# Between two expert layers: the first half's chain ahead of the second combine, gathers and scatters in two groups

**Trace summary.** One profiled execution on the slowest core, in us unless ns is written; L12 is line 12 of the kernel. 1 busy time (PEld: TensorE's weight loads), 2 busy tenths in 40 slices (PEclk: granted clock), 3 DMA queues, 4 the chain that ended last, 5 costly groups with the idle time before them and its releaser, 6 DMA issues.

```text
span 762.0 us, 13194 instructions
## 1 busy us (share of the span) xinstructions
PE 551.9 (72%) x3830; PEld 472.1 (62%) x3845; DVE 356.6 (47%) x1306; ACT 240.0 (31%) x615; POOL 306.9 (40%) x415
## 2 busy tenths in 40 slices
PE   4998439999742535999864169959980599999930
PEld 2676319999632534989522147737770599999930
DVE  6788830001509745001249948887787022222232
ACT  1453005555310101655310023425420233333310
POOL 6000277648360162969450000000005777457634
PEclk9998559999955555999985569969965599999985
DMA  9930013324210010444110070030001122122222
GB/s 281 301 119 2 14 59 93 92 76 107 80 49 0 10 54 27 123 113 128 49 38 2 16 219 1 0 111 1 1 1 38 53 77 70 43 57 73 59 65 62
DMA packets 74485, 52.65 MB, mean 69 GB/s; under 512 B 9339, under 2 KB 67620, under 8 KB 74285
## 3 DMA queue, kind: packets, MB, share of 16 engines
q1 hardware_dynamic: 68301, 39.58, 18.0%
q0 software_dynamic: 6144, 12.60, 5.9%
HBM read 32.71 MB, written 19.43 MB: 68 GB/s over the span
## 4 chain that ended last, share of the span: by engine, by line
PE 53%; DVE 19%; issue 17%; another core or an unknown queue 4%; POOL 4%; DMA 2%; SPq 1%; ACT 1%; POOLq 0%; DVEq 0%; ACTq 0%
PE bank L1612 21%; PE bank L1626 14%; PE bank L1445 5%; PE bank L1600 2%; POOL XNR L553 2%; PE bank L1533 2%; PE bank L1502 2%; DVE XNR L804 2%; DVE stats L780 1%; POOL YG L553 1%; PE bank L1522 1%; PE bank L1565 1%; DVE X L1002 1%; DVE minus_half_vyy L798 1%
## 5 line engine op out<-in xcount | busy, mean ns | idle before, releaser
L539 POOL DMA_INDIRECT xs<-XNR,slot_i x96 | 94.2, 981 | 264.8 <-DVE slot_i L962 243.4
L1612 PE MATMUL bank<-xT,wcur 128*128 128x128 f32 x1288 | 179.7, 285 | 1.2 <-issue 0.4
L1612 PEld LDWEIGHTS bank<-xT,wcur 128*128 128x128 f32 x1288 | 164.3, 198 | 5.7 <-issue 2.1
L987 DVE TENSOR_TENSOR hT<-gb,bank 128x512 f32<-128x512 f32 x46 | 31.7, 688 | 109.0 <-ACT gb L647 109.0
L1002 DVE SCALAR_TENSOR_TENSOR X<-XNR,gates,X 128x128 f32<-128x128 f32 x48 | 14.3, 370 | 133.0 <-DMA XNR<-ys,slot_i 133.0
L571 POOL COPY wcur<-WA 128x512 f32 x92 | 56.4, 616 | 20.9 <-PE bank L1612 18.3
L553 POOL DMA_INDIRECT XNR<-ys,slot_i x48 | 47.1, 982 | 34.9 <-DMA ys<-Y 23.6
L1600 PE MATMUL bank<-ident,xrow 128*128 128x128 f32 x138 | 39.4, 289 | 26.4 <-DMA xrow<-xs 16.0
L647 ACT ACTIVATE hT<-bank 128x512 f32<-128x512 f32 (+1 forms) x92 | 45.1, 491 | 41.1 <-issue 16.4
L553 POOL DMA_INDIRECT YG<-ys,slot_i x48 | 48.1, 1001 | 11.1 <-issue 10.7
L655 ACT ACTIVATE Y<-bank 128x128 f32<-128x128 f32 x138 | 38.3, 278 | 42.2 <-PE bank L1626 30.5
(11 more groups left out here) (311 smaller groups left out, 1044.3 us busy)
## 6 DMA issues: line engine op xcount, KB each, us to landing
xrow<-xs SPq DMA_DIRECT2D x138, 64.0 KB
ys<-Y SPq DMA_DIRECT2D x138, 64.0 KB
WA<-in_fc_dram SPq DMA_DIRECT2D x16, 256.0 KB, 4.4
xs<-zeros SPq DMA_DIRECT2D x2, 1472.0 KB, 10.5
WA<-in_pj_dram SPq DMA_DIRECT2D x8, 256.0 KB, 6.0
WB<-in_fc_dram SPq DMA_DIRECT2D x8, 256.0 KB, 4.6
WB<-in_pj_dram SPq DMA_DIRECT2D x8, 256.0 KB, 6.6
xs<-XNR,slot_i POOLq DMA_INDIRECT x96
```

The lines of the kernel that those rows point to most:

```text
L539: pool.indirect_dma_start(out=xs_dram[g], out_offset=bass.IndirectOffsetOnAxis(ap=slot_i[:, k, t:t + 1], axis=0), in_=XNR[:, t, :], in_off ...
L987: dve.tensor_tensor(hT[s][:, :, :], gb[s % 2][:, :, :], bank[2 + s % 2][:, :].rearrange("p (c t) -> p c t", c=4), ALU.mult).then_inc(ex_mu ...
L1612: ins = pe.matmul(dst, wcur[:, s4, at:at + P], xT[s4 % 2][:, :], start=True, stop=not L["bias"])
```

**Starting point.**

- time, median of 3 runs: 757.04 us (757.03 to 758.2)
- profiled execution, its own time: 763.77 us
- its span: 762.0 us, 13194 instructions
- TensorE busy: 551.9 us (72%)
- VectorE busy: 356.6 us (47%)
- ScalarE busy: 240.0 us (31%)
- GpSimd busy: 306.9 us (40%)
- last slot of the first expert layer ends on TensorE: at 203.2 us of the span
- first transpose of the second expert layer: at 298.6 us

**Task.**

```python
x = x + _L0_ffn_ref(_layernorm(x, axis=-1), ...)            # 8 experts, 2 for each token
x = x + _L1_xattn_ref(_layernorm(x, axis=-1), ctx, ctx, ...)
x = x + _L1_ffn_ref(_layernorm(x, axis=-1), ...)            # 8 experts, 2 for each token

def _L1_xattn_ref(query, key, value, Wq, bq, Wk, bk, Wv, bv):
    q, k, v = query @ Wq.T + bq, key @ Wk.T + bk, value @ Wv.T + bv     # 32 keys a batch
    probs = softmax(q @ k.T / sqrt(128))
    return probs @ v

def _L1_ffn_ref(x, Wr, br, W1, b1, W2, b2):
    topk_w, topk_idx = top_k(x @ Wr + br, 2)
    gate = softmax(topk_w), at topk_idx
    h = relu(x @ W1[e] + b1[e]); y = h @ W2[e] + b2[e]
    return sum over e of gate[e] * y[e]

# third block's feed-forward, prepared ahead: a ternary weight and a convolution of 3 taps
def weight_quant(w):
    scale = 1.0 / clip(mean(abs(w)), 1e-05)
    return clip(round(w * scale), -1, 1) / scale
```

**Patch.** On GpSimd, the 16 gathers of half 1 are cut in two groups of 8: those into XNR as before, those into YG only when the attention values of half 0 are made (`a1_o`). The 16 scatters of half 0 for the second layer are cut too: the first 8 when routed, the other 8 when the attention values of half 1 are made. On VectorE, the weight sums go into the softmax of half 0, the ternary weights behind it; half 0's attention is added and normalised ahead of the combine of half 1; that combine is split in its two choices, one ahead of `choices`, one between `choices` and `places` (the router cut in three); half 1 is normalised by itself. The taps go behind the attention values of half 0, on both engines. The means of the weights go to another PSUM bank.

```diff
@@ GpSimd, experts
-                scatter(GROUPS * layer, 0, MOVES)
+                scatter(GROUPS * layer, 0, GT)
+                if layer == 1:
+
+                    pool.wait_ge(a1_o, B)
+                scatter(GROUPS * layer, GT, MOVES)
@@ GpSimd, after experts(0)
-            gather(1, 0, MOVES)
+            gather(1, 0, GT)
+            pool.wait_ge(a1_o, GB)
+            gather(1, GT, MOVES)
@@ ScalarE
                 evac_xt(3, batches)
+                router(1 * GROUPS + g)
                 if g == 0:
                     evac_xt(2, range(GB, B))
-                router(1 * GROUPS + g)
@@ VectorE: router(layer, g) is cut into choices, places and shares
+            def router(layer, g):
+                choices(layer, g)
+                places(layer, g)
+                shares(layer, g)
@@ VectorE
+            def combine_one(m, k):
+                g = m % GROUPS
+                src = (XNR[:, g * GT:(g + 1) * GT, :], YG[g][:, :, :])[k]
+                dve.wait_ge(gathered[g][k], 16 * GT * (m // GROUPS + 1))
+                for j in range(GT):
+                    t = g * GT + j
+                    ins = dve.scalar_tensor_tensor(out=X[:, t, :], in0=src[:, j, :], scalar=gates[:, k, t:t + 1],
+                                                   in1=X[:, t, :], op0=ALU.mult, op1=ALU.add)
+                if k < TOPK - 1:
+                    link(ins)
+                else:
+                    ins.then_inc(combined, 1)
+                    dve.wait_ge(combined, m + 1)
...
@@ VectorE, attention1_softmax
                 if g == 0:
-
-                    ternary_weights()
+                    weight_sums()
@@ VectorE, ternary_weights (its last four lines, the taps, become weight_taps)
-                dve.tensor_scalar(mean, bank[0][:, GT * K:GT * K + 2], 1.0 / (D * F2), 1e-5, ALU.mult, ALU.max).then_inc(fs_read, 1)
+                dve.tensor_scalar(mean, bank[6][:, 0:2], 1.0 / (D * F2), 1e-5, ALU.mult, ALU.max).then_inc(fs_read, 1)
...
+            def weight_taps():
@@ VectorE, order of the stretch
             combine(0)
             layer_norm(half(0), XN0, xn_ready)
-            weight_sums()
             attention1_softmax(0)
-            combine(1)
+            ternary_weights()
             attention1_add(0)
-
-            layer_norm(everything, XNR[:, :, :], xn_ready)
-            router(1, 0)
+            layer_norm(half(0), XN0, xn_ready)
+            combine_one(1, 0)
+            weight_taps()
+            choices(1, 0)
+            combine_one(1, 1)
+            places(1, 0)
+            layer_norm(half(1), XN1, xn_ready)
+            shares(1, 0)
             attention1_softmax(1)
             attention1_add(1)
             layer_norm(half(1), XN1, xn_ready)
@@ TensorE, means
                 pe.wait_ge(fs_sum, 1)
-                pe.matmul(bank[0][:, GT * K:GT * K + 2], ones_f[:, :], wmean[:, 0, 0:2], start=True, stop=True).then_inc(fs_mm, 1)
+                pe.wait_ge(ex_y, SLOTS)
+                pe.matmul(bank[6][:, 0:2], ones_f[:, :], wmean[:, 0, 0:2], start=True, stop=True).then_inc(fs_mm, 1)
@@ TensorE, order of the stretch
             experts(0, [UP0], DOWN0)
+            transposes(2, range(GB))
+            attention1_scores(2, 0)
+            means()
+            attention1_values(0)
             taps()
-            pe.wait_ge(s1_evac, 2)
-            transposes(2, range(GB))
-            means()
-            attention1_scores(2, 0)
-            attention1_values(0)
             logits(3, 0, gate1)
+            ranks(1, 0)
             transposes(2, range(GB, B))
-            ranks(1, 0)
             attention1_scores(2, 1)
```

More of the change, by code:

```diff
@@ L909, in attention, with choices @@
                 ln_scale(half(1), XNR[:, GT:TILES, :], xn_ready)
-            def router(layer, g):
+            def choices(layer, g):
                 r = layer * GROUPS + g
                 flat = [P, GT, E]
-                half_tiles = slice(g * GT, (g + 1) * GT)
                 dve.wait_ge(lg_mm, r + 1)
@@ L945, in router, with places @@
                 dve.tensor_tensor(de[:, :], m2[:, :], m1[:, :], ALU.subtract).then_inc(dl_ready, 1)
+            def places(layer, g):
+                r = layer * GROUPS + g
+                flat = [P, GT, E]
+                half_tiles = slice(g * GT, (g + 1) * GT)
                 dve.wait_ge(rank_mm, r + 1)
@@ L970, in router, with shares @@
                 dve.wait_ge(experts_known, r + 1)
+            def shares(layer, g):
+                r = layer * GROUPS + g
+                half_tiles = slice(g * GT, (g + 1) * GT)
                 dve.wait_ge(ex_ready, r + 1)
@@ L994, in products @@
                     multiply(t, t % RING)
-            def combine(m):
[L997 to L1008, removed]
+            def combine_one(m, k):
[11 more added lines that the diff above has]
+                    dve.wait_ge(combined, m + 1)
+            def combine(m):
+                for k in range(TOPK):
+                    combine_one(m, k)
             def setup1():
```

**Predicted.** A chain of small steps, mostly VectorE's, was taken as the bound: start 13.7 us sooner, part given back by the longer chain, net 3 us, or 10 without the wait. Between them, 5 us off: 752 us, range 745.5 to 758.5.

**Outcome.** Faster: a run takes 1.7% less time than it did.

The changed kernel took 744.69 us in the median of 4 runs (744.28 to 745.4), beside 757.37 us for the kernel before (757.03 to 758.2): ratio 0.9832, 95% interval 0.9815 to 0.9849. That is 12.7 us faster. I had forecast 752 us with a range that ended at 745.5.

A forecast was written before the change was run, and what follows sets the result against it.

The forecast's parts named there:

- The earlier start: Half 0's norm on VectorE begins at about 227.2 us instead of 240.89, 13.7 us sooner, the "remote" wait ending at 217.2.
- the case without the wait: VectorE's "remote" wait before half 0's softmax isn't met at all: norm 8 us sooner again, 10 us off the time.
- 3 and 8: Net 3 us gained if VectorE still meets the wait; half 0's norm 8 us sooner again if it does not.
- the case with the wait: VectorE still waits before half 0's softmax, behind 8 gathers, until 217.2 us: net 3 us gained.
- The longer chain: From half 0's norm to half 1's softmax, now more serial: 34 us in all, against 23.2 before.
- The feared case: VectorE meets another 8.3 us wait in the second gather group or the scatters: 762 us; chance of slower 0.18.

**Why the prediction had the direction right and the size too small.**

**The main cause.** In a burst of 16 indirect DMAs of GpSimd, issued one every 1.26 us, signals between the other engines, the semaphores on which one step waits for another, arrive late from the ninth DMA on at the earliest: in a trace of before TensorE ends half 0's scores at 218.63 us and VectorE goes on with them at 223.68. The kernel before has two such bursts in this stretch, and both hit the chain that starts the second expert layer. Cutting each in two groups of 8 with a pause between, with everything else as before, took the kernel from 761.92 to 750.69 us on one chip (ratio 0.9843). The whole change has the ratio 0.9832, and the whole change with its bursts left whole has 0.9966 (755.86 us beside 757.62). On the chip with 761.92 us new order and pauses together took 747.08 us, so 11.2 of 14.8 us came with the cut. The cut is what carries the gain.

**The new order adds to it only once the bursts are cut.** With short pauses of 1.9 and 1.6 us in place of the change's waits, the new order took 747.08 us where the old order with the same pauses took 750.69 on the same chip: 3.6 us. Without the cut the new order gave 1.8 us (755.86 against 757.62), less than moving the weight work alone, which gave 5.5 us (752.15). The reason: with whole bursts the new order puts half 0's add and norm, and half 1's softmax, right where signals are late.

**Where the 13.1 us lie.** The second expert layer starts at 294.13 us in a trace of before at an ordinary time, and at 281.03 after; the spans, 756.0 and 742.5 us, differ by 13.5. Step by step:

| step, us | before (ordinary trace) | after | gained |
|---|---|---|---|
| the norm with half 0 in it begins, at | 237.33 | 218.84 | 18.5 |
| from there to half 1's softmax | 23.2 | 33.0 | -9.9 |
| softmax to half 1's second norm | 9.35 | 9.35 | 0 |
| that norm up to its scaling | 7.2 | 4.8 | 2.3 |
| scaling to the logits on VectorE | 8.2 | 6.0 | 2.2 |
| logits to the second expert layer | 8.9 | 8.95 | 0 |

**The earlier start: right in kind, too small in size.** The prediction saw that VectorE takes up half 0's scores late behind the gathers, called it a wait for something held up by the gather traffic, and supposed that it would still be met behind the first 8 gathers, at 217.2 us. This is the step that failed. The changed kernel starts the softmax at 208.88 us, 0.04 us behind TensorE. In a group of 8 there is no such wait at all: the trouble comes with the length of the burst, not with its end. That the wait ended 1.5 us behind the last gather in the trace I had did not mean that the gather released it; in a second trace of before it ended at 223.68, with a gather still to be issued. The prediction had priced the case without the wait too, with half 0's norm at about 219 us (it began at 218.84), and put it at 10 us off; its own terms, 3 and 8, make 11. It then named 5, nearer to the case with the wait. Its terms came from an execution 6.4 us slower than the median, in which the wait was 8.3 us instead of 5.05, and were taken off the median: its 11 us and the 5.5 us that the second burst cost in that execution (below) make 16.5, against 12.7 measured.

**The longer chain: right in sum.** I had added up 34 us from half 0's norm to half 1's softmax, against 23.2; it is 33.0. The logits in it took 6.2 us (223.84 to 230.03) instead of 7.6; the 7.6 are what half 1's logits took in the trace I had (282.12 to 289.73), where signals were late. The other terms are within 0.4 us.

**The second burst: left out.** The sum held nothing for the 16 scatters of half 0 for the second layer. In before they ran beside half 1's second norm, whose steps wait for one another, and there 2.3 us went in gaps of up to 0.85 us (3.9 us in the slower execution that I had read, with gaps of up to 1.23). The logits behind it came 2.2 us sooner too (1.6 us in the slower execution, 7.6 against 6.0). These 4.5 us could have been read from the timeline of before, where a norm of 8 tiles that no burst disturbed took 4.8 us to its scaling (198.86 to 203.64) and this one 8.7:

```profile
273.43 1.65 DVE L780 BATCH_NORM_STATS2 stats<-X 128x6 f32<-128x128 f32 x8
...
279.96 0.17 DVE L799 SCALAR_TENSOR_TENSOR rstd<-minus_half_vyy,rstd 128x8 f32<-128x8 f32 x1 [1.23 <-DVE minus_half_vyy L798]
...
282.12 2.14 DVE L804 TENSOR_SCALAR XNR<-X,mv,rstd 128x128 f32<-128x128 f32 x8 [0.53 <-DVE rstd L799]
```

**The feared case did not come.** The unexplained wait was not met again in the second group of gathers beside half 0's norm: that norm took 5.0 us from its statistics to its scaling (218.84 to 223.84). With whole bursts it took 8.0 us (221.42 to 229.46), so the fear was right for the kernel without the cut.

**What stays open.** What makes the signals late was not found. VectorE's waits for its own last instruction were late as well as TensorE's signals, so it is not one engine's. It is not late work of TensorE: in the new order with whole bursts TensorE began its next work at 217.01, and the signal for the work before reached VectorE only at 220.70. Instructions that wait for no signal kept their times in the middle of a burst. Instruction fetches do not explain it either: in the trace of before at an ordinary time the DMA view shows no queue but that of the gathers from 210.7 to 223.6 us, and the late softmax began at 223.68. Nor do the transfers fall behind: in that trace the first packet of the first, the ninth and the sixteenth gather came 1.67, 1.68 and 1.66 us after its issue began. With the weight work alone moved, VectorE went on 1.68 us after the sixteenth's issue ended, no later than the 1.85 us behind an eighth. So a backlog of transfers, the idea that led to the pause, is not shown; that the pause removes the lateness is.

The change waits for attention values where the short pause waits for the DMAs themselves; the two were not run on the same chip, so their 744.69 and 747.08 us don't say which is better. Gathers and scatters were not cut one without the other. By the traces of the new order with whole bursts and of the change, about 6.5 us lie in the gathers' part (half 0's logits on VectorE at 235.65 instead of 230.03, 5.6 us later, from a softmax begun 0.9 us earlier) and about 5.1 us in the scatters' part (the second expert layer starts at 291.74 instead of 281.03, 10.7 us later, of which 5.6 were there at the logits). One more idle time of this kind is left in the kernel after, 10.8 us of VectorE that "remote" ends at 111.92 us, behind the first layer's scatters. TensorE had finished what VectorE waited for at 107.45, so 4.5 us of it are lateness; whether a pause helps there was not tried.

**What to carry to other kernels.**

Where GpSimd issues a long row of indirect DMAs beside a chain of small dependent steps on other engines, look at the steps from the ninth DMA on: idle time that the profile puts down to "remote" (an event whose source it doesn't show) while the producer has long ended, or small gaps between instructions of one engine that wait for each other. A pause of under 2 us after 8 DMAs, a wait for their own landing, removed such losses here and cost no reordering; try it first. Reorder the chain after that: the new order was worth 1.8 us with the long bursts in place and 3.6 us with them cut.

**What the runs showed of the hardware that I had not expected.**

- In a burst of 16 indirect DMAs (128 rows of 512 bytes each, one every 1.26 us) the other engines' signals were on time through the first eight and up to 5.05 us late (8.3 in another execution) later in it. Where it sets in differs: the first late signal fell in the ninth gather with the new order and whole bursts (217.22 us) and in the eleventh in a trace of before (218.63), while in the scatters of that trace a signal in the ninth was on time (269.10 to 269.14) and the first gap fell in the twelfth. In the run with the short pause one signal was 0.6 us late just behind the eighth. VectorE's wait for its own previous result, with no gap otherwise, had gaps of 0.3 to 1.2 us. The landing of the sixteenth gather reached VectorE on time, 1.68 us after its issue ended.
- The lateness outlasts the burst a little: the last gap ended at 228.45 us where the last gather's issue ended at 225.9. In the first layer of the kernel after a signal due at 107.45 came at 111.92, 3.1 us behind the end of the sixteenth scatter's issue.
- It differs between executions: the late start of half 0's softmax was 5.05 us in one trace and 8.3 us in another. The kernel before took 757.6 us on one chip and 761.9 on another; that lateness is the reason is not shown.
- A pause of 1.6 to 1.9 us, until the first eight had landed, was enough to clear it but for the 0.6 us named above.
